# A fused attention and FFN layer on eight cores: the causal mask of the cores with the first tokens is added on VectorE instead of on TensorE

## The chip, the cores and the metric

The kernel runs on the 8 cores of one Trainium2 chip. The time is that of the slowest core, in microseconds (us) on the device, and the number compared is the median over several executions.

There are four sequences of 2048 tokens, and two cores share each. The even cores (`p = 0` in the code) own tokens 0 to 1151 of their sequence, the odd cores (`p = 1`) own tokens 1152 to 2047. No core waits for another. The two kinds of core run two different programs, which come out of one source by a `Plan` with other numbers in it: wherever the source says `P.ahead`, it means the even cores.

## What is computed

Cut to what matters, for one sequence `x` of 2048 x 2048:

```
xn = layernorm(x)
q, k, v = split(xn @ w_atten.T)             # 16 heads of 128
q, k = rope(q), rope(k)
att = (q @ k.T) / sqrt(128)                 # per head
att = where(causal, att, -inf)              # <- the change is about this step
y = softmax(att) @ v
s = y @ w_proj.T
h = silu(xn @ w_gate) * (xn @ w_up)
h = h with the 2 largest by magnitude of each 4 kept
out = x + s * silu(h @ w_down)
```

## The kernel before, in words

On an even core there are 9 blocks of 128 queries for each of 16 heads, so 144 pairs of head and block. The code calls such a pair a window, `w`. In a window the queries of block `j` meet `j + 1` blocks of keys (`P.blocks(w)`, 1 to 9); only the last of these key blocks, the one on the diagonal, needs the mask. The order of the blocks within a head is 0, 1, 2, 4, 5, 6, 7, 3, 8.

Nothing schedules the work at run time. Each engine runs its own list of instructions in the order in which the source writes it, and the lists meet at semaphores. Around the change the lists of an even core are these, window by window:

- **TensorE** runs `scores(w)` (L568, the product of q and k into PSUM in pieces of at most 512 columns; then L570, the product of an identity matrix with a 128x128 mask tile of 0 and -1e30, accumulated onto the last 128 columns). Then comes a share of the projections of x to q, k and v of later heads (`steps`, L537 for q and k, L525 for v), then `values(w - 4)` (L597, probabilities times v), then a second share of projections. The shares are cut by a table so that each window has about the same number of columns. `scores(w)` waits for the exponentials of window `w - 2` (`a_ex`), and projection unit `u` waits until ScalarE has emptied its bank of unit `u - 2` (`a_u`).
- **VectorE** runs `largest(w)` (L928, the row maximum of the scores, read from PSUM; L933, that maximum times minus the scale), then `divide(w - 1)` (L941, one over the row sum; L947, the probabilities times it, to bf16), then `rope` for each q or k unit that was completed in window `w - 2` (three instructions on 128x384: L868, L873, L879). A unit of v has no rope.
- **ScalarE** runs the exponential of the window (L800, which also sums the rows), and empties PSUM banks: L720 for q and k units, with two copies L725 and L726 that swap halves for the rotation, L709 for v units, L745 for the output of `values`.
- **SyncE** issues one transposing DMA for each window (`turn`, L442), which waits for L947. `values(w)` waits for that DMA; it is placed four windows later.

The window loop of VectorE:

```
        for w in range(P.nw + 1):
            if P.ahead:
                if w < P.nw:
                    largest(w)
                if w:
                    divide(w - 1)
```

After the last window come the output projection (L639), the gate and up products (L670) and the down products (L688), in which TensorE works through without the other engines in its way.

Odd cores have 112 windows of 10 to 16 key blocks, turn the probabilities on TensorE, and keep the mask product in either version.

Of the kernel before, what the change touches and what calls it, by code (L numbers as in the profile page):

```python
# [10 lines left out]
ALU = mybir.AluOpType  # L11
# [15 lines left out]
class Arena:  # L27
# [26 lines left out]
    "dX0", "dX1", "dX2", "dX3", "v_bs", "v_ba", "a_ln", "a_rs", "v_mn", "a_bn", "v_nx", "a_nx", "p_xt", "a_xe",  # L54
    *[f"dA{i}" for i in range(7)], *[f"dB{i}" for i in range(8)],
    "p_u", "a_u", "dSW0", "dSW1", "a_sw", "dT0", "dT1", "dT2", "v_t1", "v_t2", "v_ro",
    "p_s", "v_mx", "v_nm", "a_ex", "v_rc", "v_nr", "p_t", "a_te", "p_pv", "a_y",
    "p_pj", "a_se", "dS0", "dS1", "dS2", "dS3",
    "p_gt", "p_up", "a_si", "v_h", "a_hq", "a_hb", "v_ch",
    "dSP0", "dSP1", "dSP2", "dHR0", "dHR1", "dHR2", "dHR3",  # L60
# [280 lines left out]
def build_nc():  # L341
# [40 lines left out]
    psum = st.enter_context(nc.psum_tensor("ps", [128, 8 * 512], F32)).ap()  # L382
# [4 lines left out]
    S = {name: st.enter_context(nc.semaphore(name)) for name in SEMS}  # L387
# [105 lines left out]
    def prog_tensor(e, P, M):  # L493
# [59 lines left out]
        def scores(w):  # L553

            h, j = w // P.nb, P.block(w)
            at, n = P.scores_at(w), 128 * P.blocks(w)
            for u in P.needed(w):
                if w % P.nb == 0 or u not in P.needed(w - 1):
                    e.wait_ge(S["v_ro"], P.rope_no[u] + 1)
            if w == 0:  # L560
                e.wait_ge(S["a_xe"], 2 * P.nln)
            elif not P.ahead:
                e.wait_ge(S["a_ex"], w)
            elif w >= 2:
                e.wait_ge(S["a_ex"], w - 1)
            cuts = [0] + [c - at for c in (512, 1024, 1536) if at < c < at + n] + [n]
            for c0, c1 in zip(cuts[:-1], cuts[1:]):
                e.matmul(psum[:, at + c0:at + c1], M.qh[h % 3][:, j * 128:(j + 1) * 128], M.kh[h % 3][:, c0:c1],  # L568
                         start=True, stop=(c1 != n))
            mm = e.matmul(psum[:, at + n - 128:at + n], M.id[:], M.mk[:], start=False, stop=True)  # L570
            mm.then_inc(S["p_s"])

        def turn_p(w):
# [36 lines left out]
        for w in range(P.nw):  # L610
            scores(w)
            if P.ahead:
                steps(P.parts[w][0])
                if w >= P.pvlag:
                    values(w - P.pvlag)
            else:
                if w >= 2:
                    values(w - 2)
                steps(P.parts[w][0])
                if w:  # L620
                    turn_p(w - 1)
            steps(P.parts[w][1])
# [36 lines left out]
        for m in range(P.nfill, P.npair):  # L659
            t, b = m % P.nt, m % 3  # L660
            for up in range(2):
                n = NA + 16 + 2 * (m // P.nt) + up
# [5 lines left out]
                w = M.ringB[(n - NA) % P.nrb][:].rearrange("p (c d) -> p c d", d=128)  # L668
                for f in range(NF):
                    mm = e.matmul(ps[2 * b + up][:, 0:P.tw], w[:, f, :], M.xn_own[:, f, t * P.tw:(t + 1) * P.tw],  # L670
                                  start=(f == 0), stop=(f == NF - 1))
                mm.then_inc(S["p_up" if up else "p_gt"])
        for n, (fc, q) in enumerate(P.down):
# [9 lines left out]
            w = M.ringB[(pc - NA) % P.nrb][:].rearrange("p (c d) -> p c d", d=128)  # L683
            for t in range(P.nt):
                if fc >= P.fcs and q == 0:
                    e.wait_ge(S["a_g"], P.nt * (fc - P.fcs) + t + 1)
                for j in range(16):
                    mm = e.matmul(ps[P.nt * (fc % P.fcs) + t][:, 0:P.tw], w[:, j, :],  # L688
                                  M.hT[16 * q + j][:, t * P.tw:(t + 1) * P.tw],
                                  start=(q == 0 and j == 0), stop=(q == 3 and j == 15))  # L690
# [164 lines left out]
    def prog_vector(e, P, M):  # L855
# [66 lines left out]
        def largest(w):  # L922

            b = w % 2
            e.wait_ge(S["p_s"], w + 1)
            if w >= 2:
                e.wait_ge(S["v_nm"], w - 1)
            e.tensor_reduce(mx[b][:], psum[:, P.scores_at(w):P.scores_at(w) + 128 * P.blocks(w)],  # L928
                            mybir.AxisListType.X, ALU.max).then_inc(S["v_mx"])
            e.wait_ge(S["v_mx"], w + 1)  # L930
            if w >= 2:
                e.wait_ge(S["a_ex"], w - 1)
            e.tensor_scalar_mul(nm[b][:], mx[b][:], -SCALE).then_inc(S["v_nm"])  # L933
# [16 lines left out]
# [6 lines that stand above are left out]
            else:  # L956
# [4 lines that stand above are left out]
            if w >= P.lag:  # L961
                for u in P.early[w - P.lag] + P.late[w - P.lag]:
                    if u in P.rope_no:
                        rope(P.rope_no[u])
# [187 lines left out]
```

## Time and profile before

| what | us |
|---|---|
| median of 3 executions (lowest, highest) | 2183.7 (2183.61, 2193.91) |
| the profiled execution's own time | 2187.39 |
| its span on the slowest core, core 6 | 2185.7 |
| spans of the even cores 0, 2, 4, 6 | 2176.4, 2184.9, 2176.9, 2185.7 |
| spans of the odd cores 1, 3, 5, 7 | 2143.3, 2152.4, 2147.5, 2150.0 |
| TensorE busy on core 6 | 2109.3 |
| VectorE busy on core 6 | 853.1 |
| first and last row maximum (L928) start on core 6 | 66.8, 569.3 |

The profiled execution is one of its own, not among the three of the median. Its span runs from the first to the last instruction of the slowest core, and the rest of its own time lies around that. The four even cores are the long ones. Busy time is a sum over the whole span; the windows of attention take up only the stretch between the two times in the last line.

### The profile page before, as it was taken

What the parts mean: (1) busy time and instruction counts of PE and PEld (TensorE: products, weight loads), DVE (VectorE), ACT (ScalarE), POOL (GpSimd) and SP (SyncE); (2) the same over time, 40 slices, a digit from 0 to 9 for tenths busy, and PEclk for the clock granted to TensorE, in tenths of its full rate; (3) what the DMA queues carried; (4) which work ended last, traced back from release to release, by engine and by line L of the source; (5) the groups of instructions that cost most, each with busy time, mean ns of one, the idle gap of its engine ahead of it and who ended that gap; (6) DMA issues with size and microseconds to landing.
All of it is one profiled execution on the core that took longest, in us unless ns stands there. A gap on an engine that the chain in (4) does not pass through costs nothing.

```text
span 2185.7 us, 39483 instructions; the slowest of 8 cores (2143.3 to 2185.7 us)
## 1 busy us (share of the span) xinstructions
PE 2109.3 (97%) x13880; PEld 1323.3 (61%) x13920; DVE 853.1 (39%) x1543; ACT 657.4 (30%) x1490; POOL 136.8 (6%) x260
## 2 busy tenths in 40 slices
PE   4999989999899999999999999999999999999998
PEld 3666666666566666666666666666665666666665
DVE  5677777777200443334444433344444110111011
ACT  5666656665331222222222222222221000000000
POOL 0000000000000000000000000000000000000000
PEclk9999999999999999999999999999999999999999
DMA  9665666646666333344343444454444966665561
GB/s 245 94 99 96 107 83 104 104 84 112 98 149 144 68 68 69 68 68 68 68 69 67 83 87 79 89 91 89 91 88 87 301 134 128 133 126 112 127 133 45
DMA packets 176602, 227.18 MB, mean 104 GB/s; under 512 B 104850, under 2 KB 141714, under 8 KB 174738
## 3 DMA queue, kind: packets, MB, share of 16 engines
q0 software_dynamic: 36864, 134.23, 37.1%
q1 hardware_dynamic: 139538, 90.34, 16.5%
q8 instruction: 118, 1.93, 0.4%
q14 instruction: 82, 0.67, 0.1%
HBM read 306.84 MB, written 28.31 MB: 153 GB/s over the span
## 4 chain that ended last, share of the span: by engine, by line
PE 87%; DVE 5%; DMA 5%; issue 3%; DVEq 0%; ACT 0%; SPq 0%; ACTq 0%
PE ps L670 44%; PE ps L688 23%; PE ps L537 6%; PE ps L639 6%; PE ps L525 5%; DMA arena<-arena 3%; DVE arena L928 2%; PE ps L597 1%; PE ps L568 1%; DMA arena<-xN 1%; PE ps L513 1%; DVE arena L868 1%; DVE arena L873 1%; DVE arena L897 0%; DVE arena L947 0%
## 5 line engine op out<-in xcount | busy, mean ns | idle before, releaser
L670 PE MATMUL ps<-arena 128*128 128x384 bf16 x5952 | 967.4, 326 | 0.0
L670 PEld LDWEIGHTS ps<-arena 128*128 128x128 bf16 x5952 | 582.4, 98 | 384.8
L688 PE MATMUL ps<-arena 128*128 128x384 bf16 x3072 | 499.4, 326 | 2.5 <-DVE arena L1008 2.5
L688 PEld LDWEIGHTS ps<-arena 128*128 128x128 bf16 x3072 | 300.5, 98 | 201.4 <-issue 2.9
L1008 DVE TENSOR_TENSOR arena<-arena,ps 128x384 f32<-128x384 f32 x186 | 102.9, 553 | 658.9 <-PE ps L670 632.3
L537 PE MATMUL ps<-arena 128*128 128x384 bf16 x1536 | 284.6, 331 | 4.3 <-ACT arena L720 4.1
L838 ACT ACTIVATE arena<-arena 128x384 f32<-128x384 f32 x192 | 100.5, 524 | 607.4 <-DVE arena L1008 607.4
L537 PEld LDWEIGHTS ps<-arena 128*128 128x128 bf16 x1536 | 144.5, 99 | 88.9 <-issue 11.7
L1015 DVE TENSOR_TENSOR arena<-arena 128x384 f32<-128x384 f32 x48 | 26.8, 559 | 424.2 <-ACT arena L853 414.9
L853 ACT ACTIVATE arena<-ps 128x384 f32<-128x384 f32 x48 | 23.6, 491 | 475.5 <-PE ps L688 469.8
L800 ACT ACTIVATE arena<-ps,arena 128x128 f32<-128x128 f32 (+2 forms) x144 | 114.5, 795 | 123.6 <-DVE arena L941 122.3
L928 DVE TENSOR_REDUCE arena<-ps 128x1 f32<-128x128 f32 (+2 forms) x144 | 118.0, 820 | 62.3 <-PE ps L570 62.1
L525 PE MATMUL ps<-arena 128*128 128x256 bf16 x1152 | 140.8, 273 | 0.8 <-ACT arena L709 0.8
L639 PE MATMUL ps<-arena 128*128 128x384 bf16 x768 | 128.0, 330 | 0.5 <-ACT arena L745 0.5
L1052 POOL DMA_DIRECT2D arena<-wgu x128 | 67.7, 529 | 949.8 <-PE ps L670 842.3
L834 ACT ACTIVATE arena<-ps 128x384 f32<-128x384 f32 x186 | 90.9, 488 | 110.8 <-PE ps L670 110.8
L525 PEld LDWEIGHTS ps<-arena 128*128 128x128 bf16 x1152 | 109.2, 98 | 15.1 <-issue 1.3
L639 PEld LDWEIGHTS ps<-arena 128*128 128x128 bf16 x768 | 75.8, 99 | 51.9 <-issue 3.7
L839 ACT CAST arena<-arena 128x384 bf16<-128x384 f32 x192 | 95.2, 496 | 0.0
L947 DVE TENSOR_SCALAR arena<-arena 128x128 bf16<-128x128 f32 (+2 forms) x144 | 79.8, 554 | 30.0 <-DVE arena L941 24.9
L982 DVE TENSOR_TENSOR arena<-arena 128x1536 bf16<-128x1536 f32 x48 | 84.4, 1758 | 5.4 <-DVE arena L979 0.5
L597 PE MATMUL ps<-arena 128*128 128x128 bf16 x720 | 64.3, 220 | 22.5 <-DMA arena<-arena 21.8
(50 smaller groups left out, 1102.3 us busy)
## 6 DMA issues: line engine op xcount, KB each, us to landing
arena<-wgu POOLq DMA_DIRECT2D x128, 512.0 KB, 6.1
arena<-wd POOLq DMA_DIRECT2D x64, 512.0 KB, 6.3
arena<-wqkv POOLq DMA_DIRECT2D x48, 512.0 KB, 7.1
arena<-xN SPq DMA_DIRECT2D x9, 1024.0 KB, 12.9
d_s<-arena SPq DMA_DIRECT2D x48, 192.0 KB, 2.8
d_hT<-arena SPq DMA_DIRECT2D x24, 384.0 KB, 5.7
arena<-d_hT SPq DMA_DIRECT2D x4, 2304.0 KB, 17.6
arena<-d_s SPq DMA_DIRECT2D x48, 192.0 KB, 5.8
```

The costliest lines, as they stand in the source:

```text
L525: mm = e.matmul(bank[:, (mi // NF) * 256:(mi // NF + 1) * 256], xn(tc * 128, 128, f), wv[f // 8][:, f % 8, :], start=(f == 0), stop=(f == ...
L537: mm = e.matmul(bank[:, 0:cols], w[:, f, :], xn(tok, cols, f), start=(f == 0), stop=(f == NF - 1))
L597: mm = e.matmul(ps[7 - w % P.npv][:, 0:128], v[:, k, (h % 2) * 128:(h % 2 + 1) * 128], M.pT[w % P.npt][:, k, :], start=(k == 0), stop=(k = ...
L639: mm = e.matmul(ps[(4 + k) % 6][:, 0:P.tw], w[:, yc, :], M.yav[:, yc, t * P.tw:(t + 1) * P.tw], start=(yc == 0), stop=(yc == NF - 1))
L670: mm = e.matmul(ps[2 * b + up][:, 0:P.tw], w[:, f, :], M.xn_own[:, f, t * P.tw:(t + 1) * P.tw], start=(f == 0), stop=(f == NF - 1))
L688: mm = e.matmul(ps[P.nt * (fc % P.fcs) + t][:, 0:P.tw], w[:, j, :], M.hT[16 * q + j][:, t * P.tw:(t + 1) * P.tw], start=(q == 0 and j == 0 ...
L800: e.activation(M.pexp[w % P.npe][:, 0:n], psum[:, P.scores_at(w):P.scores_at(w) + n], AF.Exp, bias=nm[w % 2][:], scale=SCALE, accum_out=de ...
L834: e.activation(M.sg[m % 2][:], src, AF.Silu).then_inc(S["a_si"])
L838: e.activation(M.qv[t][:, r, :], M.h[m % 2][:], AF.Square).then_inc(S["a_hq"])
L839: e.copy(M.hbf[t][:, r, :], M.h[m % 2][:]).then_inc(S["a_hb"])
L928: e.tensor_reduce(mx[b][:], psum[:, P.scores_at(w):P.scores_at(w) + 128 * P.blocks(w)], mybir.AxisListType.X, ALU.max).then_inc(S["v_mx"])
L1008: e.tensor_tensor(M.h[m % 2][:], M.sg[m % 2][:], up, ALU.mult).then_inc(S["v_h"])
```

## The change

On the even cores TensorE no longer multiplies the identity with the mask: the last product of q and k ends its group and signals `p_s`. VectorE adds the 128x128 mask tile (bf16, in SBUF) onto the last 128 columns of the scores where they lie in PSUM (f32), signals itself through a new semaphore `v_mk`, waits for that, and then takes the row maximum as before. It waits once for the load of the mask tile. On the odd cores nothing changes. No other instruction moves: on each engine the rest stands in the same order.

```diff
@@ scores(w), TensorE
             for c0, c1 in zip(cuts[:-1], cuts[1:]):
-                e.matmul(psum[:, at + c0:at + c1], M.qh[h % 3][:, j * 128:(j + 1) * 128], M.kh[h % 3][:, c0:c1],
-                         start=True, stop=(c1 != n))
-            mm = e.matmul(psum[:, at + n - 128:at + n], M.id[:], M.mk[:], start=False, stop=True)
+                mm = e.matmul(psum[:, at + c0:at + c1], M.qh[h % 3][:, j * 128:(j + 1) * 128], M.kh[h % 3][:, c0:c1],
+                         start=True, stop=(P.ahead or c1 != n))
+            if not P.ahead:
+                mm = e.matmul(psum[:, at + n - 128:at + n], M.id[:], M.mk[:], start=False, stop=True)
             mm.then_inc(S["p_s"])
@@ largest(w), VectorE
             b = w % 2
             e.wait_ge(S["p_s"], w + 1)
+            if P.ahead:
+
+                if w == 0:
+                    e.wait_ge(S["dMK"], 16)
+                last = psum[:, P.scores_at(w) + 128 * (P.blocks(w) - 1):P.scores_at(w) + 128 * P.blocks(w)]
+                e.tensor_tensor(last, last, M.mk[:], ALU.add).then_inc(S["v_mk"])
+                e.wait_ge(S["v_mk"], w + 1)
             if w >= 2:
                 e.wait_ge(S["v_nm"], w - 1)
             e.tensor_reduce(mx[b][:], psum[:, P.scores_at(w):P.scores_at(w) + 128 * P.blocks(w)],
```

## Rows read from the trace of the kernel before

**Rows 1.** The page of core 6: its span, and busy time by engine.

```profile
span 2185.7 us, 39483 instructions; the slowest of 8 cores (2143.3 to 2185.7 us)
PE 2109.3 (97%) x13880; PEld 1323.3 (61%) x13920; DVE 853.1 (39%) x1543; ACT 657.4 (30%) x1490; POOL 136.8 (6%) x260
```

**Rows 2.** The cores: span and mean granted TensorE clock, the longest odd one.

```profile
core 3: 2152.4 us, clock 0.994
```

**Rows 3.** Groups of instructions, 60 to 582 us: busy, mean ns of one, idle before.

```profile
L928 DVE TENSOR_REDUCE arena<-ps 128x1 f32<-128x128 f32 (+2 forms) x144 | 118.0, 820 | 62.3 <-PE ps L570 62.1
L947 DVE TENSOR_SCALAR arena<-arena 128x128 bf16<-128x128 f32 (+2 forms) x144 | 79.8, 554 | 30.0 <-DVE arena L941 24.9 <-DMA arena<-arena 4.7
L879 DVE TENSOR_TENSOR arena<-arena 128x384 bf16<-128x384 f32 x94 | 52.5, 558 | 10.1 <-DVE arena L873 0.5
```

**Rows 4.** The row maximum's line alone: duration min/median/max in ns, first and last start.

```profile
L928 DVE TENSOR_REDUCE arena<-ps x144: 281/824/1357, 66.8 to 569.3; 128x1 f32<-128x128 f32 x16, 128x1 f32<-128x256 f32 x16, 128x1 f32<-128x384 f32 x16, 128x1 f32<-128x640 f32 x16
```

**Rows 5.** The timeline of VectorE: start us, duration us, and idle before in brackets.

```profile
208.35 1.09 DVE L928 TENSOR_REDUCE arena<-ps 128x1 f32<-128x896 f32 x1 [0.89 <-PE ps L570]
...
244.49 1.22 DVE L928 TENSOR_REDUCE arena<-ps 128x1 f32<-128x1024 f32 x1
245.88 0.15 DVE L933 TENSOR_SCALAR arena<-arena 128x1 f32<-128x1 f32 x1 [0.17 <-DVE arena L928]
...
246.39 0.69 DVE L947 TENSOR_SCALAR arena<-arena 128x896 bf16<-128x896 f32 x1 [0.17 <-DVE arena L941]
246.99 0.55 DVE L868 TENSOR_TENSOR arena<-arena 128x384 f32<-128x384 bf16 x1
247.46 0.55 DVE L873 TENSOR_TENSOR arena<-arena 128x384 f32<-128x384 bf16 x1
248.11 0.56 DVE L879 TENSOR_TENSOR arena<-arena 128x384 bf16<-128x384 f32 x1
248.59 0.69 DVE L928 TENSOR_REDUCE arena<-ps 128x1 f32<-128x512 f32 x1
...
252.23 1.35 DVE L928 TENSOR_REDUCE arena<-ps 128x1 f32<-128x1152 f32 x1
...
254.67 0.28 DVE L928 TENSOR_REDUCE arena<-ps 128x1 f32<-128x128 f32 x1
```

**Rows 6.** The timeline of TensorE over the same windows.

```profile
207.95 0.22 PE L570 MATMUL ps<-arena 128*128 128x128 bf16 x1
...
229.69 0.38 PE L597 MATMUL ps<-arena 128*128 128x128 bf16 x4 [0.33 <-ACT arena L720]
...
241.64 0.22 PE L570 MATMUL ps<-arena 128*128 128x128 bf16 x1
241.70 1.58 PE L525 MATMUL ps<-arena 128*128 128x256 bf16 x13
...
248.36 0.22 PE L570 MATMUL ps<-arena 128*128 128x128 bf16 x1
...
251.65 0.22 PE L570 MATMUL ps<-arena 128*128 128x128 bf16 x1
...
255.57 0.27 PE L568 MATMUL ps<-arena 128*128 128x256 bf16 x1 [0.80 <-ACT arena L800]
```

**Rows 7.** The timeline of ScalarE: the exponential of the widest window.

```profile
254.11 1.22 ACT L800 ACTIVATE arena<-ps,arena 128x1152 f32<-128x1152 f32 x1 [2.88 <-DVE arena L941]
```

**Rows 8.** A tensor_tensor that reads PSUM, later in the kernel (whole span).

```profile
L1008 DVE TENSOR_TENSOR arena<-arena,ps 128x384 f32<-128x384 f32 x186 | 102.9, 553 | 658.9 <-PE ps L670 632.3 <-ACT arena L834 26.6
```

**Rows 9.** Who TensorE waited for, 60 to 582 us: total, times, longest.

```profile
PE ps L597 <- DMA arena<-arena: 21.8, 8, 6.8
PE ps L537 <- ACT arena L720: 4.1, 4, 1.2
...
PE ps L568 <- ACT arena L800: 1.3, 3, 0.8
```

**Rows 10.** The timeline of VectorE behind a long wait of TensorE for a transposing DMA.

```profile
297.68 0.56 DVE L928 TENSOR_REDUCE arena<-ps 128x1 f32<-128x384 f32 x1 [2.54 <-PE ps L570]
```

More of the change, by code:

```diff
@@ L56 @@
     "p_u", "a_u", "dSW0", "dSW1", "a_sw", "dT0", "dT1", "dT2", "v_t1", "v_t2", "v_ro",
-    "p_s", "v_mx", "v_nm", "a_ex", "v_rc", "v_nr", "p_t", "a_te", "p_pv", "a_y",
+    "p_s", "v_mk", "v_mx", "v_nm", "a_ex", "v_rc", "v_nr", "p_t", "a_te", "p_pv", "a_y",
     "p_pj", "a_se", "dS0", "dS1", "dS2", "dS3",
```

## The prediction, as it was put on record before the changed kernel ran

> **What bounds the kernel now.** I read the spans first. The even cores decide the time: core 6 needs 2185.7 us [rows 1], the longest odd core, core 3, 2152.4 [rows 2], so what is added to or taken from an even core's path counts in full, up to a gain of about 33 us. On core 6 TensorE is busy for 97% of the span and VectorE for 39% [rows 1]. Read by those totals alone, moving a small product off TensorE onto an engine that is 61% idle would be a gain. But the change touches only the 144 windows of attention, whose row maxima start between 66.8 and 569.3 us [rows 4], so the stage has to be read by itself.
>
> There, the reader should look at where VectorE is idle. Over the whole stage it waits for new scores (for L570) for only 62.1 us, about 0.43 us for each of the 144 windows; the other gaps are handovers between its own instructions [rows 3]. The timeline shows that even this slack is not spread evenly. In a window with a rope (94 of them in the stage, by L879's count in [rows 3]) VectorE runs without a pause: from one L928 at 244.49 to the next at 248.59, 4.10 us for 1024 columns, then 3.64 us for 512 columns [rows 5]. TensorE meanwhile gives a new set of scores every 3.3 us (L570 at 248.36 and at 251.65, [rows 6]; from 241.64 to 251.65 three windows, 3.34 each). In a window without a rope VectorE needs little: 2.44 us from 252.23 to 254.67 although that is the widest [rows 5]. So VectorE falls behind in the 12 rope windows of each pair of heads and catches up in the 6 windows in which v is projected. I call the distance from L570's start to L928's start the lag. With nothing queued it is 0.40 us (L570 at 207.95, L928 at 208.35 [rows 5, 6]; VectorE was idle in front of it, so that is the resting state). Twelve windows later it is 252.23 - 248.36 = 3.87 us [rows 5, 6].
>
> The last thing to see is that this lag already touches TensorE. The exponential of the widest window begins at 254.11, lasts 1.22 us [rows 7], and the scores two windows on start at 255.57 after 0.80 us idle, released by it [rows 6]. Without that wait they would have begun at 254.77, so for the widest window a lag of about 3.1 us is what TensorE lets pass unpunished. VectorE has no reserve where the change puts its new work.
>
> **What is removed.** 144 products L570. Each one's duration of 0.22 us [rows 6] is mostly pipeline; what it takes from TensorE is the distance to the next instruction's start, 241.64 to 241.70 [rows 6], 0.055 us. That gives 144 x 0.055 = 7.9 us as an upper bound of the gain, were nothing else changed. The scores are also signalled 0.055 us sooner.
>
> **What is added.** On VectorE one tensor_tensor of 128x128 per window and a handover from it to the row maximum. The trace has no such form writing to PSUM. One of 384 columns that reads PSUM takes 553 ns [rows 8]. The row maxima give the price of a column: 1.35 us at 1152 and 0.28 at 128 [rows 5], so 1.04 ns. Then 553 - 256 x 1.04 = 0.29 us for 128 columns. For the handover the rows give two values: L928 to L933 leaves 0.17 us idle, while L873 (247.46, 0.55 long) to L879 (248.11) leaves 0.10 us [rows 5]. The new work costs VectorE 0.39 to 0.46 us per window; I take 0.43. All of it lies on the path from scores to exponential. In total it is 62 us, against the 62.1 us of slack of the stage: even perfectly spread there would be nothing left.
>
> **The rule on semaphores weighed.** The rows just read put the price of a wait between two dependent instructions of VectorE at 0.10 to 0.17 us. The Trainium skill (VectorE: DVE Perf Modes, "The DRAIN you can't avoid") says otherwise: the engine empties its pipe after each instruction anyway, and a semaphore between two of them costs nothing extra. By that rule the price per window would be the 0.29 us of the instruction alone, and the same sum as below would end near 2195 us. The trace speaks against it, since instructions with no dependence between them start before the one in front has ended (L868 at 246.99 starts 0.09 us before L947's end at 247.08).
>
> **The sum for two heads (18 windows).** Before: the lag rose from 0.40 to 3.87 in 12 rope windows, and TensorE had been held 0.33 us in between [rows 6], so VectorE loses (3.47 + 0.33) / 12 = 0.32 us per rope window on TensorE. After: 0.32 + 0.43 + 0.055 = 0.80 us, over 12 windows 9.7 us. How much of this lag may pass? For the widest window 3.1 - 0.43 = 2.7 us, since the added instruction also delays the exponential. A narrow window's maximum is up to 1.07 us shorter [rows 5], and its exponential is shorter by something similar, so up to about 4.5 us there. I take 3.6 us in the mean, which leaves 3.6 - 0.4 = 3.2 us of room. The rest, 9.7 - 3.2 = 6.5 us, is time in which TensorE stands still. In the six windows without rope VectorE then needs, in the mean, less than TensorE: a mean rope window costs it 0.82 + 0.17 + 0.51 + (0.55 - 0.09) + 0.47 + 0.65 + 0.48 = 3.56 us (L928, the gap behind it, L933's start to L947's, L947 less the overlap, and the three steps of the rope, [rows 3, 5]); without the last three terms it is 1.96, and with the new work 2.39 us. TensorE needs 3.28, so 0.9 us comes back per window, over five in all, and the room is empty again for the next pair of heads. The recovery doesn't give TensorE back what it lost.
>
> Against 6.5 us stand what TensorE waits there now, 0.33 + 0.80 = 1.1 us, and the removed products, 18 x 0.055 = 1.0 us. Net +4.4 us per pair of heads. There are 94 rope windows, or 7.8 times twelve: +34 us. To be taken off: TensorE sometimes stands still for a transposing DMA, 21.8 us in 8 waits [rows 9]. Behind the long ones VectorE has caught up (idle for 2.54 us before the row at 297.68, [rows 10]), and that room of about 3 us is given anew each time. For three such long waits I take off 9 us. That leaves +25 us; since the first head's windows are irregular (its projections wait for little), I take **+24 us**: the profiled execution would go from 2187.4 to about 2211, and the median of 2183.7 to **2208 us**. The two before-times differ by 3.7 us, 0.2%, and the forecast is made against the median. After the stage nothing changes, so the loss is carried to the end in full.
>
> **The rivals.**
> - *VectorE is full, the lag passes through to TensorE* (the forecast, 0.66): 2208 us, own range 2197 to 2220.
> - *The lag is swallowed* (0.14). If TensorE is held only at a lag well above 3.6 us, the projections between the scores cover the delay. At a room of 5.5 instead of 3.2 us it is 7.8 x 2.3 us less than the forecast, 2190 us. With a room without end only the removed products would count: 2183.7 - 7.9 = 2176 us. VectorE's own work hardly allows that, 12 x 3.99 + 6 x 2.39 = 62.2 us per pair of heads against 18 x 3.34 = 60.1 of TensorE; it would have to be done while TensorE waits for transposes. For it speaks that TensorE waited only 1.3 us for L800 in the stage and 4.1 us for L720 [rows 9], against it that the lag of 3.87 us did cost 0.80 us. This is the case on the other side, and it decides from a room of 6.3 us (3.2 + 24 / 7.8) on. Of its 0.14, 0.04 is faster by over 0.5% and 0.10 is within it, to which the cheap handover adds.
> - *The wait costs nothing beyond the instruction* (0.05): 0.29 us per window instead of 0.43. Per pair 12 x 0.14 = 1.7 us less, 7.8 x 1.7 = 13 us less than the forecast: 2195 us. The gap of 0.17 us in front of L933 [rows 5] speaks against it. It is what the rule of the Trainium skill (VectorE: DVE Perf Modes, "The DRAIN you can't avoid") would make of this kernel.
> - *The transposes come too late as well* (0.10). Each L947 comes later by the added lag, so the DMA behind it is issued later, and `values` four windows on waits longer. Eight waits [rows 9], each up to 2 us longer, give +16 us: 2224 us. Against it: when TensorE is held, `values` is late too.
> - *A tensor_tensor onto PSUM is dearer than thought* (0.05). If reading and writing the bank and handing it over takes 0.60 us, each pair costs 12 x 0.17 = 2.0 us more, 7.8 x 2.0 = 16 us: also 2224 us.
>
> **How the numbers follow.** About 0.5% (11 us) is what a measurement of this kernel can tell from no change. The bounds: 0.39 instead of 0.43 us per window takes off 7.8 x 12 x 0.04 = 4 us, 0.46 adds 3 us. A room one and a half us larger takes off 12 us, half a us smaller adds 4 us. Together with the cases at 2190 to 2195 and at 2224 the range is 2190 to 2225 us; about 1 in 10 is left out on the side of the swallowed lag and 1 in 10 above. Slower by over 0.5% (from 2194.6 us) has 0.83: the forecast's 0.66, the two dearer cases' 0.15, 0.02 of the cheap handover. Within 0.5% has 0.13 (0.10 of the swallowed lag, 0.03 of the cheap handover), faster 0.04.
>
> **What would show it in the profile after.** VectorE's new group: 144 of 128x128, mean near 290 ns, with 0.10 to 0.17 us idle between it and the row maximum. VectorE's idle time before its first instruction of a window falls from 62.1 us to well under 40. TensorE's waits for L800, L720 and L709 in the stage rise from 6 us to some 40. The last row maximum starts near 593 instead of 569.3 us, and what follows is as long as before. The odd cores don't move. The prediction is wrong if TensorE's waits for ScalarE stay below 15 us, or if the stage ends later by much more than these waits, which would be the DMA's doing.

## The result, and the profile after

| | before | after |
|---|---|---|
| median, us | 2185.89 | 2224.86 |
| ratio after / before, 95% interval | | 1.0164, 1.0134 to 1.0193 |
| profiled execution's own time, us | 2187.39 | 2226.57 |
| spans of the even cores 0, 2, 4, 6 | 2176.4, 2184.9, 2176.9, 2185.7 | 2224.4, 2216.8, 2224.4, 2214.8 |
| spans of the odd cores 1, 3, 5, 7 | 2143.3, 2152.4, 2147.5, 2150.0 | 2150.6, 2155.3, 2151.5, 2151.7 |

The kernel became slower by 39.0 us where 24 were forecast; the time lies at the upper edge of the stated range. The medians are of four executions each (before, one more than the three ahead). Medians are over all executions; ratios, single executions named below and means of the even cores leave out any half of the chip (cores 0 to 3 or 4 to 7) that ran at a lower clock, and without the one such execution, of 2520.85 us, the median after is 2223.14.

The page of the kernel after (core 4, its slowest): the span, busy time by engine, and the chain that ended last, in shares of the span.

```profile
span 2224.4 us, 39484 instructions; the slowest of 8 cores (2150.6 to 2224.4 us)
PE 2110.6 (95%) x13736; PEld 1314.3 (59%) x13776; DVE 895.3 (40%) x1687; ACT 655.9 (29%) x1490; POOL 137.2 (6%) x260
PE 78%; DVE 11%; issue 6%; DMA 4%; DVEq 1%; ACT 0%; SPq 0%; ACTq 0%
```

Against [rows 1] (there core 6, here core 4) VectorE's busy time is higher by 42.2 us, and yet its share is still 40%. Read by totals it is no more a bottleneck than it was.

The groups of VectorE's instructions between 60 and 620 us: busy, mean ns of one, idle before (core 4, to be held against [rows 3]; the row maximum is now L936, L947 is L955, and L932 is new).

```profile
L936 DVE TENSOR_REDUCE arena<-ps 128x1 f32<-128x128 f32 (+2 forms) x144 | 118.7, 825 | 25.3 <-DVE ps L932 25.1
L955 DVE TENSOR_SCALAR arena<-arena 128x128 bf16<-128x128 f32 (+2 forms) x144 | 79.7, 553 | 29.1 <-DVE arena L949 24.8 <-DMA arena<-arena 4.0
...
L932 DVE TENSOR_TENSOR ps<-ps,arena 128x128 f32<-128x128 f32 x144 | 42.4, 294 | 38.7 <-PE ps L568 38.6
```

The new addition takes 294 ns. Behind it the row maximum stands idle 25.3 us in 144 windows, 0.176 us each. VectorE's idle time in front of its first instruction of a window, 62.1 us before, is 38.6 us. Note that the stage is also some 40 us longer.

The timeline of VectorE in two windows with a rope (start us, duration us, idle before in brackets):

```profile
249.04 0.29 DVE L932 TENSOR_TENSOR ps<-ps,arena 128x128 f32<-128x128 f32 x1
249.51 0.82 DVE L936 TENSOR_REDUCE arena<-ps 128x1 f32<-128x640 f32 x1 [0.17 <-DVE ps L932]
...
252.95 0.29 DVE L932 TENSOR_TENSOR ps<-ps,arena 128x128 f32<-128x128 f32 x1
253.42 0.96 DVE L936 TENSOR_REDUCE arena<-ps 128x1 f32<-128x768 f32 x1 [0.17 <-DVE ps L932]
...
257.13 0.29 DVE L932 TENSOR_TENSOR ps<-ps,arena 128x128 f32<-128x128 f32 x1
```

From the start of one addition to the next it is 3.91 and 4.18 us, without a pause. The addition itself puts the row maximum 0.47 us later. The timeline of TensorE in the same windows:

```profile
249.12 0.49 PE L568 MATMUL ps<-arena 128*128 128x512 bf16 x2
249.45 1.46 PE L537 MATMUL ps<-arena 128*128 128x384 bf16 x8
250.75 0.22 PE L598 MATMUL ps<-arena 128*128 128x128 bf16 x1
250.81 0.81 PE L537 MATMUL ps<-arena 128*128 128x384 bf16 x4
252.54 0.81 PE L537 MATMUL ps<-arena 128*128 128x384 bf16 x4 [0.92 <-ACT arena L721]
253.18 0.54 PE L568 MATMUL ps<-arena 128*128 128x512 bf16 x2
...
256.79 1.03 PE L525 MATMUL ps<-arena 128*128 128x256 bf16 x8 [1.00 <-ACT arena L721]
257.88 0.38 PE L568 MATMUL ps<-arena 128*128 128x512 bf16 x1
```

TensorE now also needs 4.06 and 4.48 us from the last product of one set of scores to that of the next (249.34, 253.40 and 257.88; the row at 249.12 holds a product of 512 columns and one of 256, that at 253.18 one of 512 and one of 384, and the one at 257.88 is the second half of 1024 columns, the first being missing from the trace). In each window it stands still in the middle of its projections, because ScalarE hasn't emptied the bank of two units ago: that copy (L721) stands behind the exponential in ScalarE's list, and the exponential waits for VectorE.

Who TensorE waited for on core 6, the core of [rows 9], from 60 to 614 us (total, times, longest):

```profile
PE ps L568 <- ACT arena L801: 15.4, 16, 2.1
PE ps L537 <- ACT arena L721: 14.8, 15, 2.5
PE ps L598 <- DMA arena<-arena: 13.4, 10, 2.1
PE ps L525 <- ACT arena L710: 4.9, 4, 2.1
PE ps L525 <- ACT arena L721: 3.7, 4, 1.2
PE ps L598 <- ACT arena L746: 3.4, 2, 2.7
PE ps L568 <- DVE arena L880: 2.8, 1, 2.8
```

The waits for the other two engines come to 46 us together with two small rows not shown, against 9 us before (the rows of [rows 9] with their smaller companions). The last row maximum on core 6 starts at 605.1 us instead of 569.3 [rows 4], 35.8 us later. What comes after it is 1609.7 us long, before 1616.4 us, of which one wait for the last transposing DMAs, counted in [rows 9], took 5.4 us and takes 1.5 now. So the loss lies within the windows of attention.

### The profile page after: what moved, and what is told of

It is laid out like the page before. It is cut to its first block, busy times and chain, and to the rows that moved or that the text cites. A ratio compares the mean times of both kernels' runs of the same rounds, so it can differ in the third digit from the quotient of the medians.

```text
span 2224.4 us, 39484 instructions; the slowest of 8 cores (2150.6 to 2224.4 us)
## 1 busy us (share of the span) xinstructions
PE 2110.6 (95%) x13736; PEld 1314.3 (59%) x13776; DVE 895.3 (40%) x1687; ACT 655.9 (29%) x1490; POOL 137.2 (6%) x260
## 4 chain that ended last, share of the span: by engine, by line
PE 78%; DVE 11%; issue 6%; DMA 4%; DVEq 1%; ACT 0%; SPq 0%; ACTq 0%
PE ps L671 43%; PE ps L689 22%; PE ps L640 6%; DVE arena L936 4%; PE ps L537 3%; DMA arena<-arena 3%; PE ps L525 2%; DVE arena L874 2%; DVE arena L869 2%; DVE ps L932 1%; DMA arena<-xN 1%; DVE arena L949 1%; PE ps L598 1%; PE ps L513 1%; PE ps L568 1%
## 5 line engine op out<-in xcount | busy, mean ns | idle before, releaser
L936 DVE TENSOR_REDUCE arena<-ps 128x1 f32<-128x128 f32 (+2 forms) x144 | 118.7, 825 | 25.3 <-DVE ps L932 25.1
L955 DVE TENSOR_SCALAR arena<-arena 128x128 bf16<-128x128 f32 (+2 forms) x144 | 79.7, 553 | 29.1 <-DVE arena L949 24.8
```

## The experiments

Ratios are to the unchanged kernel, measured beside each experiment on the same chip. The spans of the even cores scatter by 10 to 30 us, so their mean is given as well: 2179.3 us for the kernel before (48 spans beside e1 to e4, and the same from 32 beside e5 to e8, on another chip), 2218.3 for the kernel after (14 spans). The edits are shown against the kernel after, those of e7 and e8 against the kernel before, in the lines that matter; in e3 the addition of the kernel after is taken out as in e1.

The theory is that of the prediction: in windows with a rope VectorE is full, and what it does more there passes to TensorE. The rivals are that the longer way from scores to exponential counts and not VectorE's time, that only the sum of VectorE's work counts, or that the missing product or the banks do it.

### Removal alone (e1)

```diff
-                e.tensor_tensor(last, last, M.mk[:], ALU.add).then_inc(S["v_mk"])
-                e.wait_ge(S["v_mk"], w + 1)
```

> The even cores get neither the mask product nor the addition, so their diagonal blocks go unmasked: the removal alone. Theory (VectorE is full, and what it does more per window comes back as waiting of TensorE): VectorE's window is as long as before, TensorE's 0.055 us shorter; 2 to 8 us under before, so about 2180 us, with VectorE's idle time in front of the row maximum near 60 us in the stage. Rival (the earlier signal from TensorE or the missing product itself disturbs the stage): not below before.

Measured: two executions, 2202.4 and 2203.9 us; mean of the even cores 2186.5 us (12 spans), against 2179.3 before. The expected gain is absent. The profiled execution's core 0, the slowest, waited in the stage:

```profile
PE ps L598 <- DMA arena<-arena: 40.2, 12, 9.0
...
PE ps L537 <- ACT arena L721: 5.1, 5, 1.5
...
PE ps L568 <- ACT arena L801: 1.0, 2, 0.7
```

The waits for ScalarE are as before, so the missing product does no harm there. But TensorE waited 40.2 us for transposing DMAs on this core, and 18 to 26 us on the other three, where it was 15 to 22 us before. That TensorE spends in front of these DMAs what it gets ahead is a reading of these rows; the table behind e7 has more on it. With two executions and a spread of 28 us among the cores, whether the removal alone costs something or nothing is not settled; that it gains 8 us is unlikely.

### Addition alone (e2)

```diff
-            if not P.ahead:
-                mm = e.matmul(psum[:, at + n - 128:at + n], M.id[:], M.mk[:], start=False, stop=True)
+            mm = e.matmul(psum[:, at + n - 128:at + n], M.id[:], M.mk[:], start=False, stop=True)
```

> The changed kernel with the mask product put back on the even cores, so the mask is applied twice: the addition alone, no removal. Theory (in the windows with a rope TensorE goes at VectorE's pace, so its 0.055 us are hidden there, and count only in the some five of 18 windows in which it runs freely): 0 to 4 us above the changed kernel, 2225 to 2229 us. Rival (the two parts add up): 8 us above it, 2233 us, as much as the removal alone gives against before.

Measured: 2223.61 us, ratio 1.0176 (1.0132 to 1.0220); mean of the even cores 2219.3, 1.0 us above the kernel after, which the scatter of the spans (2214 to 2228) does not tell from nothing. The 8 us of the rival are ruled out, and the whole loss is the addition's: 40.0 us above before. But the reason given in the expectation, that the product is hidden where TensorE goes at VectorE's pace, is not what the waits show. Those for ScalarE and VectorE would have to be shorter by it, and they are the same (45.5 us in the mean of the even cores, 45.4 after). Shorter are those for the transposing DMAs, 12.0 us instead of 17.7.

### The same work off the path to the exponential (e3)

```diff
             e.tensor_scalar_mul(nm[b][:], mx[b][:], -SCALE).then_inc(S["v_nm"])
+            if P.ahead:
+                e.wait_ge(S["v_mk"], w + 1)
+                e.tensor_tensor(scr[:], scr[:], M.mk[:], ALU.add).then_inc(S["v_mk"])
+                e.wait_ge(S["v_mk"], w + 2)
```

> No mask on the even cores; VectorE instead adds the mask tile to a 128x128 tile in SBUF that nobody reads, with the same waits in front and behind, after the row maximum and its scaling. The addition takes VectorE the same time, 0.45 to 0.50 us per window, but no longer lies between the scores and the exponential. Theory (the time VectorE is occupied is what counts): within 8 us of the changed kernel, 2217 to 2226 us. Rival (the longer way from scores to exponential is what holds TensorE): near the run with no mask, under 2195 us.

Measured: executions of 2221.3 and 2227.1 us; mean of the even cores 2219.4 (16 spans). This separates the two theories: nothing is added between the scores of a window and its exponential, and nothing is written to PSUM by VectorE, yet the time is that of the kernel after. A window of VectorE from its timeline (core 4):

```profile
242.76 0.55 DVE L937 TENSOR_REDUCE arena<-ps 128x1 f32<-128x384 f32 x1
243.48 0.15 DVE L942 TENSOR_SCALAR arena<-arena 128x1 f32<-128x1 f32 x1 [0.17 <-DVE arena L937]
243.59 0.29 DVE L945 TENSOR_TENSOR arena<-arena 128x128 f32<-128x128 f32 x1
244.12 0.16 DVE L954 RECIPROCAL arena<-arena 128x1 f32<-128x1 f32 x1 [0.24 <-DVE arena L945]
244.46 0.35 DVE L960 TENSOR_SCALAR arena<-arena 128x256 bf16<-128x256 f32 x1 [0.17 <-DVE arena L954]
```

From the start of the scaling (243.48) to that of the product with the reciprocal (244.46) it takes 0.98 us, where it was 0.51 before (245.88 to 246.39, [rows 5]): 0.47 us more, the same dose. What counts for the time is how long VectorE is occupied, not where in the window it is, nor whether the operand lies in PSUM. The place is not without any trace: TensorE's waits for ScalarE and VectorE are 38.4 us in the mean here and 45.4 after, but those for the transposing DMAs are 22.0 instead of 17.7.

### VectorE's small instructions woven, on the kernel after (e4) and on the kernel before (e7)

`invert(w)` is the reciprocal taken out of `divide`. On the kernel before it is called for the window before, between the row maximum and its scaling (e7):

```diff
             e.tensor_reduce(mx[b][:], psum[:, P.scores_at(w):P.scores_at(w) + 128 * P.blocks(w)],
                             mybir.AxisListType.X, ALU.max).then_inc(S["v_mx"])
+            if P.ahead and w:
+                invert(w - 1)
             e.wait_ge(S["v_mx"], w + 1)
```

On the kernel after it stands between the addition and its wait (e4):

```diff
                 e.tensor_tensor(last, last, M.mk[:], ALU.add).then_inc(S["v_mk"])
+            if P.ahead and w:
+                invert(w - 1)
+            if P.ahead:
                 e.wait_ge(S["v_mk"], w + 1)
```

> The changed kernel with VectorE's small instructions in another order: addition, reciprocal of the window before, row maximum, its scaling, product with the reciprocal. Nothing is left out. The reciprocal fills the gap of 0.17 us behind the addition, and the scaling stands between the reciprocal and its user, so two of the handovers are gone: 0.34 us per window less on VectorE. Theory (VectorE's time in the 94 windows with a rope passes to TensorE nearly in full): 94 x 0.34 = 32 us under the changed kernel, about 2193 us. Rival (room and exponential path count, and the exponential now comes no earlier than 0.17 us): under 12 us gained.

> The kernel before with VectorE's small instructions woven: row maximum, reciprocal of the window before, scaling, product. Nothing left out. Two handovers of VectorE are hidden, 0.34 us per window. Theory: the lag no longer grows in windows with a rope (0.32 - 0.34), and TensorE's waits for ScalarE in the stage, 8 to 10 us, go: 2176 to 2182 us. Rival (they are set by something else): within 3 us of before.

Measured: e4 2200.78 us, ratio to before 1.0059 (1.0035 to 1.0082); e7 2168.66 us, ratio 0.9921 (0.9891 to 0.9951). Means of the even cores: 2191.7 (36 spans) and 2163.6 us (30 spans). The timeline of VectorE in e7 (core 2):

```profile
239.85 1.08 DVE L936 TENSOR_REDUCE arena<-ps 128x1 f32<-128x896 f32 x1
240.85 0.15 DVE L928 RECIPROCAL arena<-arena 128x1 f32<-128x1 f32 x1
241.11 0.15 DVE L943 TENSOR_SCALAR arena<-arena 128x1 f32<-128x1 f32 x1
241.29 0.62 DVE L955 TENSOR_SCALAR arena<-arena 128x768 bf16<-128x768 f32 x1
241.82 0.55 DVE L868 TENSOR_TENSOR arena<-arena 128x384 f32<-128x384 bf16 x1
...
243.42 1.22 DVE L936 TENSOR_REDUCE arena<-ps 128x1 f32<-128x1024 f32 x1
```

There is no idle time in brackets any more. The reciprocal starts 0.08 us before the row maximum ends, and the scaling stands where VectorE waited for the reciprocal. From scaling to product it is 0.18 us instead of 0.51 [rows 5]. The scaling, for which the exponential waits, begins 0.18 us behind the row maximum's end, no sooner than before (0.17), so it is VectorE's time that became shorter and not the way to the exponential. The waits of TensorE in this run (core 2, its slowest):

```profile
PE ps L597 <- DMA arena<-arena: 13.4, 7, 4.5
PE ps L537 <- ACT arena L720: 1.9, 4, 0.6
PE ps L568 <- DVE arena L879: 1.5, 1, 1.5
```

No wait for the exponential is left. Put in order of VectorE's time per window against before, the four kernels read: -0.34 us, 2163.6; 0, 2179.3; +0.13, 2191.7; +0.47, 2218.3. (The first two keep the mask product on TensorE, the last two don't.) The last step, 0.34 us, makes 26.6 us, or 83% of 94 x 0.34 = 32 us. The first, from e7 to before, makes 15.7 us, about half of it. So below the full load a part is lost to slack, and near full load most of it passes. e4's expectation of 32 us was a little high, e7's of 4 to 10 us too low. In e7 the waits of core 2 for ScalarE and VectorE fell by some 6 us and those for transposing DMAs by 8 (21.1 us before on that core, 13.4 now). I had not counted the second. That a DMA issued earlier is waited for less would explain it, but e2 has as short waits (12.0) with VectorE later than before, so the reason stays open.

TensorE's waits in all these kernels, from 60 to 620 us, mean of the four even cores of one execution each:

| kernel | mask product on TensorE | for ScalarE and VectorE, us | for transposing DMAs, us |
|---|---|---|---|
| before | yes | 10.1 | 18.7 |
| e7, woven | yes | 4.6 | 11.7 |
| e2, addition as well | yes | 45.5 | 12.0 |
| e1, no mask | no | 10.0 | 27.1 |
| after | no | 45.4 | 17.7 |
| e4, after woven | no | 22.7 | 20.1 |
| e3, addition off the path | no | 38.4 | 22.0 |

Two things can be read. The waits for the two engines follow VectorE's time. And where the mask product is taken out and nothing else is changed, the waits for transposing DMAs become longer, by 8.4 us from before to e1 and by 5.7 us from e2 to after. That is most or all of the 7.9 us which the 144 products took. Why the DMAs take it is not shown, and the cores of one execution differ by up to 22 us in it (e1).

### The windows evened out (e5 and e6 on the kernel after, e8 on the kernel before)

```diff
+            if self.ahead:
+                q = self.kq
+                one = [q[0], q[1], vs[0], q[2], q[3], vs[1], q[4], q[5], vs[2]]
+                two = [q[0], q[1], vs[3], q[2], q[3], vs[4], q[4], q[5]]
```

> The changed kernel, but from the second pair of heads on the projections of v stand between those of q and k (two units with a rope, then one of v) instead of all behind the first six. Same work, nothing left out. VectorE needs 12 x 4.04 + 6 x 2.43 = 63 us for 18 windows in either order. Theory (the order makes VectorE fall behind for twelve windows, and what TensorE loses there isn't given back while VectorE idles in the windows without a rope): with the order evened out VectorE sets the pace throughout, 63 instead of 67.4 us for a pair of heads, some 25 to 30 us gained, 2193 to 2202 us. Rival (only the sum of VectorE's work counts, which is the same): within 8 us of the changed kernel.

> The same order of projections and the woven order of VectorE's small instructions, both on the changed kernel; nothing left out. VectorE then needs 63 - 18 x 0.34 = 57 us for 18 windows, TensorE 59. Theory: TensorE sets the pace again and the removal of the mask product counts, 2176 to 2186 us. Rival (transposing DMAs and the exponential become the next wait): 2190 us or more.

> The kernel before with the projections of v between those of q and k, nothing left out. Theory: the lag stays under 2 us and TensorE's waits for ScalarE of 8 to 10 us in the stage go, 2177 to 2183 us. Rival (the new order makes other waits, for weights or for the values): above 2188 us.

Measured: e5 2271.28 us (ratio 1.0383, 1.0333 to 1.0433), e6 2256.66 us (1.031, 1.0224 to 1.0397), e8 2254.70 us (1.0327, 1.0297 to 1.0357). All three expectations of a gain were wrong. By the means of the even cores (2259.3, 2240.0 and 2247.0 us) e5 is only 12.3 us above e8, where after is 39.0 us above before: in a kernel that stands still for something else, the same change costs less. TensorE's waits in e8 on core 2, 60 to 700 us:

```profile
PE ps L604 <- DMA arena<-arena: 85.6, 11, 15.2
PE ps L575 <- DVE arena L886: 2.2, 1, 2.2
PE ps L544 <- ACT arena L727: 0.8, 1, 0.8
```

The part about VectorE held: TensorE's waits for the two engines fell from 9.9 us on that core to about 3. But it waits 85.6 us for transposing DMAs. GpSimd, which loads the weights, points to a reason (timeline of core 6 in e8, then TensorE's on the same core):

```profile
229.60 1.30 POOL L1037 DMA_DIRECT2D arena<-wqkv  x2 [23.16 <-PE ps L532]
232.75 0.53 POOL L1037 DMA_DIRECT2D arena<-wqkv  x1 [1.85 <-PE ps L544]
236.23 0.53 POOL L1037 DMA_DIRECT2D arena<-wqkv  x1 [2.95 <-PE ps L544]
```

```profile
251.67 0.91 PE L604 MATMUL ps<-arena 128*128 128x128 bf16 x7 [13.91 <-DMA arena<-arena]
252.37 2.44 PE L544 MATMUL ps<-arena 128*128 128x384 bf16 x7
```

With v spread, the two pieces of v's weights come free late, and four loads of 512 KB go out within 7 us, where the kernel before issued them in twos, the twos some 15 to 20 us apart. The value products at 251.67 have then stood still for 13.9 us. The same is seen after each of the four such bunches between 150 and 400 us on this core: stops of 15.0, 13.9, 10.9 and 6.7 us, which end 8 to 18 us behind the issue of the last load. That the bunched loads hold the transposing DMAs up is read from this coincidence and not shown by a run of its own. These runs therefore don't decide whether evenness alone would have helped; they show that the order of units also sets the loads.

Four variants that would have told more have no measured time. Expected of them was: the change made only in the 54 windows without a rope, within 7 us of before; only in the 90 with one, 30 to 40 us above before; one more such addition in each of the 90 on top of the kernel after, 42 us above it, less at most 5; the mask product left out of e7, 6 to 9 us under e7. So it is not shown that the addition costs nothing in a v window. In the first v windows behind a run of ropes VectorE is still late in the kernel after: on core 6 its addition starts 6.0 and 2.9 us behind the scores in windows 36 and 37, the first two of six without a rope, and 0.4 us behind them only from window 38 on.

## Why the prediction was right, and where its size was off

The direction and the mechanism of the loss were right. VectorE was read as full in the windows with a rope at 39% busy overall, and e3 shows that it is the time VectorE is occupied which makes the loss. The size was off: 39.0 us where 24 were forecast, and 2225 is the very end of the range.

- **What is added.** 0.29 us for the instruction was forecast, 294 ns measured. For the handover I took 0.14 between the bounds of 0.10 and 0.17; measured 0.176, the upper bound. Windows with a rope that have no idle time in front of the next one, before and after, are 0.46 to 0.47 us longer in the mean (78 to 83 such windows on each even core). With 0.47 in place of 0.43 us the sum rises by 7.8 x 12 x 0.04 = 4 us. The rule of the Trainium skill (VectorE: DVE Perf Modes, "The DRAIN you can't avoid") that a semaphore costs nothing extra did not hold here. A wait of VectorE on the instruction just issued left 0.17 us idle in most places (0.10 in front of L879, 0.24 behind L945 in e3), and in e7 hiding two of them made the kernel faster by 0.8%.
- **What is removed.** The forecast gave 1.0 us per pair of heads to TensorE and at the same time let the lag grow by 0.055 us per rope window, so two thirds of it were given back and 2.7 us were left in all. e2 measures 1.0 us, within its scatter. That the number fits is luck: by the table behind e7 what stands against the 7.9 us are not more waits for ScalarE and VectorE but longer ones for the transposing DMAs, which the forecast had not connected with the product.
- **The stall, the mis-sized step.** Forecast: 6.5 us per pair of heads in 7.8 pairs, 51 us, less 9 us for the room regained behind long DMA waits, so 42 us of standing still, of which 8.6 us were there before. Measured by the rows of waits for ScalarE and VectorE: 43 us on cores 0 and 4, 49 on core 2, 46 on core 6, and 9 to 10 us before. On top comes what these rows don't show, since a product's duration of 0.22 us covers some 0.16 us of each wait behind it: 27 to 33 more waits make about 5 us (an estimate from the counts). So about 50 us against 42.
- **The lag that was built up, and what was let pass.** The first is a small part of the difference. Per window with a rope VectorE needs 4.17 us after (mean of the even cores over the windows named above) and TensorE, where it has no idle time, 3.30 (core 6), so 0.87 us instead of the 0.80 which came from one stretch of twelve windows and the cheaper handover; but the 94 ropes fall into 90 windows, two of which have two, and two ropes come before the first. That makes 90 x 0.87 = 78 us of lag where the forecast had 94 x 0.80 = 76. The other 6 us lie in what TensorE lets pass, 28 us instead of 34: the room, 3.2 us per pair of heads, and the 9 us taken off, two numbers that I had chosen, and no run separates them. One figure for the room was too coarse in any case. On core 6 the addition starts 4.6 to 5.0 us behind the scores in the windows from 442.66 to 457.33 us, with single waits of 0.2 and 0.7 us, while in windows 9 to 16 a lag of 3.4 to 3.8 us comes with waits of 0.4 to 1.2 us in six of the eight.
- **A term that was missing: TensorE's clock** (last section), 1.7 us on core 6, 6.8 us on core 4, 4.3 us in the mean of the even cores.
- **The ledger of core 6**, whose span grew by 29.1 us: waits for the two engines +37.2, hidden parts of waits +5, clock +1.7, products -7.9, waits for transposing DMAs -8.4 (21.8 to 13.4), sum 27.6. On core 4, whose span grew by 47.5 us, the same sum is +33.2 + 4.5 + 6.8 - 7.9 + 6.6 = 43.2, and 4 us stay unaccounted for. In the mean of the four, whose spans grew by 39.1 us, it is +35.3 + 5 + 4.3 - 7.9 - 1.0 = 35.7. Against the forecast's +33.4 for the standing still and -7.8 for the products, the missing 15 us are thus some 7 of standing still, 4 of clock, 3 unaccounted for and 1 that the forecast rounded off. The waits for transposing DMAs differ from core to core (13.4 to 21.5 us after, 14.9 to 21.8 before), and since the slowest of four cores counts, they are part of the result's spread.
- **The rivals.** The swallowed lag did not occur, nor did the transposes' coming too late (in the mean of the even cores 17.7 us after and 18.7 us before; with the addition alone, in e2, 12.0). That the time came out at 2225, where the two dearer cases stood, is not their doing.
- **What would show it.** Of the list, the idle time under 40 us (38.6), the waits of some 40 us (43 to 49), and the odd cores' standing still came as put down. The last row maximum came at 605 to 610 us and not at 593.

Best version seen: the kernel before with VectorE's small instructions woven (e7), 0.9921 of before. On that base too TensorE keeps the mask product: e4, which has the addition, is 28 us behind it by the means of the even cores.

## What to carry to other kernels

Read an engine's load in the stage and by kind of window. An engine at 39% of the span had 0.43 us to spare in a window of 3.5 us in the mean, and in two windows of three it went on to the next without any idle time. Price work that is moved to it by time occupied, with the handovers it brings, and look for a full engine's own handovers first: an independent small instruction placed in each of them was worth 17 us here (0.79% of 2185.9). Before changing the order of a schedule, look at what else hangs on it, here the moments at which weights are loaded.

## What the runs showed of the hardware that I had not expected

TensorE's granted clock fell to half more often than before. Stretches of 1 us on core 4 after, behind a stop of 2.15 us that ended at 204.79 (busy time and number of instructions of each engine, then the granted clock, the DMA share and GB/s), and rows of TensorE's timeline there:

```profile
205.00:206.00 1.00, 0.52 (x6) 0.34 (x5) 0.81 (x3) 0.29 (x1) 0.00 (x0) 1.00 0.64 130
206.00:207.00 1.00, 1.00 (x10) 0.76 (x8) 0.63 (x4) 0.22 (x1) 0.00 (x0) 0.73 0.01 1
207.00:208.00 1.00, 1.00 (x10) 0.93 (x9) 0.96 (x2) 0.88 (x4) 0.00 (x0) 0.50 0.00 0
208.00:209.00 1.00, 1.00 (x8) 0.73 (x6) 0.67 (x3) 0.00 (x0) 0.00 (x0) 0.50 0.00 0
```

```profile
204.79 0.27 PE L568 MATMUL ps<-arena 128*128 128x256 bf16 x1 [2.15 <-ACT arena L801]
205.65 1.76 PE L525 MATMUL ps<-arena 128*128 128x256 bf16 x11 [0.48 <-ACT arena L710]
208.06 2.36 PE L525 MATMUL ps<-arena 128*128 128x256 bf16 x12
210.42 1.47 PE L525 MATMUL ps<-arena 128*128 128x256 bf16 x12
```

The clock is at 1.2 instead of 2.4 GHz although TensorE is fully busy again, and twelve products of 256 columns take 2.36 us there where they take 1.47 a little later. In front of this fall TensorE had stood still for 2.15 us and then for 0.48. Falls also stand behind stops for the transposing DMAs (core 6 after: a stop of 2.04 us up to 158.59, a clock of 0.50 from 160 to 162), and there were two or three of them per even core before, against five or six after. Counted over the stage in stretches of 2 us (the missing share of the clock times the stretch), core 4 lost 10.2 us after and 3.4 us before, core 6 8.5 and 6.8 us, and the four even cores in the mean 9.8 and 5.5.

The other thing is the handover itself: 0.17 us between an instruction of VectorE and the next that waits for it, behind 128 columns (L932 to L936) as behind a single one (L949 to L955).
